# The position chain of a CoPE attention moved one tile ahead in its cycle of four tiles, with three place buffers

## Time and profile before

| what | us |
|---|---|
| median of three runs | 2620.83 |
| the profiled execution | 2621.11 |
| its span on the slowest core | 2619.4 |
| one MATMUL instruction 128x512 f32 into the scores (L1182, L1191; half a sum is two of them) | 0.59 |
| VectorE: adding half a sum (L1462) | 0.69 |
| VectorE: digits to one-hot (L1421), mean | 1.385 |
| VectorE: one pass over 512 columns in `near` (L1399) | 0.70 |
| VectorE: the permuting anchor pass (L1404) | 1.12 |
| ScalarE: keeping the anchor rows (L1291) | 0.60 |
| TensorE busy over the span | 2305.0 (88%) |
| VectorE busy over the span | 1803.8 (69%) |
| GpSimd busy over the span | 1505.8 (57%) |
| ScalarE busy over the span | 1206.6 (46%) |

### The profile page before, as it was taken

One profiled execution on the slowest core, in us unless ns is written; L12 is line 12 of the kernel. 1 busy time (PEld: TensorE's weight loads), 2 busy tenths in 40 slices (PEclk: granted clock), 3 DMA queues, 4 the chain that ended last, 5 costly groups with the idle time before them and its releaser, 6 DMA issues. The chain is left out here.

```text
span 2619.4 us, 35737 instructions; the slowest of 8 cores (2605.1 to 2619.4 us)
## 1 busy us (share of the span) xinstructions
PE 2305.0 (88%) x12144; PEld 1648.0 (63%) x12144; DVE 1803.8 (69%) x3146; ACT 1206.6 (46%) x2046; POOL 1505.8 (57%) x1323
## 2 busy tenths in 40 slices
PE   7785999996935999999999999999999999999864
PEld 3563545553623777777777777777777777777621
DVE  2334444552434888888888888888888888888544
ACT  0241333332124566556655665665566556655210
POOL 0002334320014788878878887888788788878322
PEclk9896999998967999999999999999999999999876
DMA  7432121112412232222322222322223222222051
GB/s 194 97 88 89 56 58 50 56 43 63 117 48 51 47 70 50 48 63 57 55 48 62 60 51 44 74 50 50 62 56 57 48 61 62 51 44 54 3 151 60
DMA packets 491651, 166.98 MB, mean 64 GB/s; under 512 B 417730, under 2 KB 447170, under 8 KB 491470
## 3 DMA queue, kind: packets, MB, share of 16 engines
q1 hardware_dynamic: 473038, 162.60, 26.8%
q10 hardware_dynamic: 18432, 2.11, 0.5%
HBM read 117.14 MB, written 47.45 MB: 63 GB/s over the span
## 5 line engine op out<-in xcount | busy, mean ns | idle before, releaser
L1552 POOL TENSOR_TENSOR c_total<-c_total,c_over 128x384 f32<-128x384 f32 (+3 forms) x896 | 830.3, 927 | 179.1 <-DVE c_over L1455 67.4
L1302 ACT ACTIVATE c_over<-c_place,c_thresholds 128x384 f32<-128x384 f32 (+4 forms) x1024 | 553.5, 607 | 192.0 <-PE c_scoreps L1182 170.7
L1155 PEld LDWEIGHTS c_pickps<-c_table,c_hot 128*128 128x128 f32 x4096 | 490.1, 194 | 113.3 <-issue 67.6
L1155 PE MATMUL c_pickps<-c_table,c_hot 128*128 128x112 f32 x4096 | 497.8, 277 | 40.5 <-DVE c_hot L1421 19.9
L1542 POOL TENSOR_TENSOR c_place<-c_place 128x1024 f32<-128x1024 f32 (+1 forms) x128 | 267.7, 2112 | 150.3 <-DVE c_place L1415 150.3
L1455 DVE TENSOR_TENSOR c_over<-c_over,c_pickps 128x384 f32<-128x384 f32 (+3 forms) x896 | 341.5, 453 | 0.0
L1532 POOL TENSOR_TENSOR c_place<-c_place 128x512 f32<-128x512 f32 x192 | 245.5, 1279 | 49.7 <-ACT c_place L1285 31.0
L1430 DVE COPY_PREDICATED c_pickps<-c_upper,c_pickps 128x256 f32<-128x256 uint32 (+1 forms) x256 | 199.8, 826 | 93.0 <-PE c_pickps L1155 93.0
L694 POOL CAST a_q<-a_q 128x1024 fp32r<-128x1024 f32 x15 | 15.6, 1042 | 430.9 <-DMA a_k<-t_ka 397.6
L676 ACT ACTIVATE a_probs<-a_turnedps 128x1024 f32<-128x1024 f32 x128 | 131.1, 1024 | 283.6 <-PE a_turnedps L570 283.6
L1217 PEld LDWEIGHTS c_softps<-c_v,c_probs 128*128 128x128 f32 x2048 | 248.7, 193 | 9.8 <-issue 1.4
(11 more groups left out here) (213 smaller groups left out, 3344.0 us busy)
## 6 DMA issues: line engine op xcount, KB each, us to landing
c_digits<-t_digits SPq DMA_DIRECT2D x128, 256.0 KB
t_tables<-c_tablesb SPq DMA_DIRECT2D x64, 256.0 KB, 4.2
c_table<-t_tables SPq DMA_DIRECT2D x256, 56.0 KB, 6.2
a_q<-t_qa SPq DMA_DIRECT2D x16, 512.0 KB
a_k<-t_ka SPq DMA_DIRECT2D x16, 512.0 KB
c_q<-t_qb SPq DMA_DIRECT2D x64, 128.0 KB
c_k<-t_kb SPq DMA_DIRECT2D x32, 256.0 KB
t_kb<-m_out SPq DMA_DIRECT2D x16, 256.0 KB, 3.8
```

The costliest lines, as they stand in the source:

```text
L1155: mm = nc.tensor.matmul(pick_ps[:, h // 4, r * 8:(r + 1) * 8, 0:WIDTH], hot[t % 2][:, h, :], table[s][:, t * 16 + h, :, :], start=True, st ...
L1302: nc.scalar.activation(over[x][:, at:at + keys, :], place[s][:, key:key + keys, t * QT:(t + 1) * QT], ACT.Relu, scale=sign, bias=threshold ...
L1552: nc.gpsimd.tensor_tensor(a, a, b, ALU.add).then_inc(s_add, 1)
```

```diff
--- before.py
+++ after.py
-        place = [sb(f"c_place{s}", [128, 8, QUAD]) for s in range(2)]
+        place = [sb(f"c_place{r}", [128, 8, QUAD]) for r in range(3)]
         over = [sb(f"c_over{x}", [128, 24, QT]) for x in range(2)]
-        rounded, anchor = sb("c_rounded", [128, QUAD]), sb("c_anchor", [128, QUAD])
...
-            return (n + 1) % 4 < 2
+            return n % 4 > 0
...
 
                 sp.wait_ge(s_anchorsb, i + 1)
-                sp.dma_start(digit_rows[s].rearrange("t p j -> p t j"), anchor_rows[:, :].rearrange("p (t j) -> p t j", t=4))\
-                    .then_inc(s_digitrows, 16)
+                for t in range(4):
+                    sp.dma_start(digit_rows[s, t].rearrange("(l h) j -> h l j", l=8), anchor_rows[:, t * 128:(t + 1) * 128])\
+                        .then_inc(s_digitrows, 16)
 
...
-                    sp.wait_ge(s_digitrows, 16 * (i + 1))
+                    sp.wait_ge(s_digitrows, 64 * (i + 1))
                 src = digit_rows[s, t].rearrange("(l h) j -> l (h j)", l=8).unsqueeze(1).to_broadcast([8, 16, 2048])
                 sp.dma_start(digits[x][:, :, :], src).then_inc(s_hotload[x], 16)
 
             def step(i, s):
-                load_hot(i, s, 2)
                 load_hot(i, s, 3)
                 if i + 2 < QUADS:
                     load_q(i + 2)
@@ -1068,7 +1067,11 @@
                     load_hot(i + 1, 1 - s, 0)
                     load_hot(i + 1, 1 - s, 1)
                 if i + 2 < QUADS:
-                    send_tables(i + 2, s)
+                    send_table(i + 2, s, 0)
+                if i + 1 < QUADS:
+                    load_hot(i + 1, 1 - s, 2)
+                if i + 2 < QUADS:
+                    send_table(i + 2, s, 1)
                 if i + 1 < QUADS:
                     load_v(i + 1, 1 - s)
 
...
@@ -1102,10 +1108,9 @@
 
                 if n == 0:
                     pe.wait_ge(s_q[i % 3], 32 * (i // 3 + 1))
-                    after(pe, s_gate, 8 * i)
+                    after(pe, s_anchorsb, i)
                 else:
-                    pe.wait_ge(s_tablesb, 2 * i + 1)
-                    after(pe, s_anchorsb, i)
+                    pe.wait_ge(s_gate, 8 * i + 4)
                 for t in range(2):
                     mm = nc.tensor.matmul(gate_ps[:, t * 256:(t + 1) * 256], q[i % 3][:, (2 * n + t) * QT:(2 * n + t + 1) * QT],
                                           knots[:, :, :].rearrange("p a m -> p (a m)"), start=True, stop=True)
@@ -1115,6 +1120,9 @@
 
                 if n == 0:
                     pe.wait_ge(s_k[i // 2 % 2], 32 * (i // 4 + 1))
+                    pe.wait_ge(s_tablesb, 2 * i + 1)
+                elif n == 4:
+                    pe.wait_ge(s_gate, 8 * i + 4)
                     pe.wait_ge(s_tablesb, 2 * i + 2)
                 else:
                     pe.wait_ge(s_gate, 8 * i + n)
...
@@ -1122,21 +1130,20 @@
                 nc.tensor.matmul(gate_ps[:, :], k[i // 2 % 2][:, key * 128:(key + 1) * 128], q[i % 3][:, :], start=True, stop=True)\
                     .then_inc(s_gateps, 1)
 
-            def places(i, s, kept=None):
+            def places(i):
 
                 pe.wait_ge(s_gate, 8 * i + 8)
-                if kept is not None:
-                    pe.wait_ge(s_tablesb, kept)
+                pe.wait_ge(s_chain, LINKS * i + 4)
+                nc.tensor.matmul(gate_ps[:, :], upto[:, :], place[i % 3][:, 4, :], start=True, stop=False)
                 pe.wait_ge(s_chain, LINKS * (i + 1))
-                nc.tensor.matmul(gate_ps[:, :], before[:, :], place[s][:, 7, :], start=True, stop=False)
-                nc.tensor.matmul(gate_ps[:, :], upto[:, :], place[s][:, 4, :], start=False, stop=True).then_inc(s_placeps, 1)
+                nc.tensor.matmul(gate_ps[:, :], before[:, :], place[i % 3][:, 7, :], start=False, stop=True).then_inc(s_placeps, 1)
 
             def turn_anchor(i):
 
-                pe.wait_ge(s_anchor, i + 1)
                 pe.wait_ge(s_edge, 4 * i + 8)
                 for t in range(4):
-                    mm = nc.tensor.transpose(gate_ps[:, t * QT:(t + 1) * QT], anchor[:, t * QT:(t + 1) * QT], ident[:, :])
+                    mm = nc.tensor.transpose(gate_ps[:, t * QT:(t + 1) * QT],
+                                             rounded[:, t * QT:(t + 1) * QT], ident[:, :])
                 mm.then_inc(s_anchorps, 1)
 
             def pick(n, between):
@@ -1221,25 +1228,27 @@
             def step(n):
                 i, s, t, x = where(n)
                 more, most = i + 1 < QUADS, i + 2 < QUADS
-                if t == 3 and more:
-                    turn_anchor(i + 1)
                 if live(n - 2):
                     shift(n - 2)
-                if t == 2 and most:
-                    tables(i + 2, 0)
+                if t == 2 and more:
+                    turn_anchor(i + 1)
                 for at in range(4):
-                    if t < 2 and more:
-                        gates(i + 1, 4 * t + at)
+                    if t == 3 and most:
+                        gates(i + 2, at)
+                    if t == 0 and more:
+                        gates(i + 1, 4 + at)
                     if at == 0 and live(n - 3):
                         values(n - 3)
                     if at < 3 and live(n - 1):
                         (logits, add_start, add_middle)[at](n - 1)
-                    if t == 2 and at == 0 and more:
-                        places(i + 1, 1 - s, 2 * i + 5 if most else None)
+                    if t == 1 and at == 0 and more:
+                        places(i + 1)
+                    if t == 2 and at == 1 and most:
+                        tables(i + 2, 0)
+                if live(n - 1):
+                    add_rest(n - 1)
                 if t == 3 and most:
                     tables(i + 2, 1)
-                if live(n - 1):
-                    add_rest(n - 1)
...
 
                 act.wait_ge(s_gateps, 8 * i + n + 1)
-                nc.scalar.activation(place[s][:, GATE_SLOT[n], :], gate_ps[:, :], ACT.Tanh, scale=0.5).then_inc(s_gate, 1)
-
-            def lift(i, s, n):
...
-                a = place[s][:, 4 * n:4 * n + 4, :]
+                a = place[i % 3][:, 4 * n:4 * n + 4, :]
                 nc.scalar.activation(a, a, ACT.Identity, bias=ones[:, 0:1]).then_inc(s_lift, 1)
 
             def keep_anchor(i):
 
                 act.wait_ge(s_anchorps, i + 1)
-                after(act, s_digitrows, 16 * i)
-                nc.scalar.activation(anchor_rows[:, :], gate_ps[:, :], ACT.Copy).then_inc(s_anchorsb, 1)
+                after(act, s_digitrows, 64 * i)
+                nc.scalar.activation(anchor_rows[:, :], gate_ps[:, :], ACT.Identity, bias=eights[:, 0:1]).then_inc(s_anchorsb, 1)
 
             def past(n, which):
...
@@ -1323,31 +1333,38 @@
                 more, most = i + 1 < QUADS, i + 2 < QUADS
                 if live(n - 4):
                     norm(n - 4)
-                if t == 3 and more:
-                    keep_anchor(i + 1)
                 if live(n - 2):
                     expo(n - 2)
-                if t < 2 and more:
+                if t == 2 and more:
+                    keep_anchor(i + 1)
+                ahead = i + 2 if t == 3 else i + 1
+                gating = t in (0, 3) and ahead < QUADS
+                if gating:
                     for at in range(4):
-                        gate(i + 1, 1 - s, 4 * t + at)
-                        past(n + 1, PAST_AT[at])
-                if t > 1 and most:
-                    keep_table(i + 2, t - 2)
-                if live(n + 1) and not (t < 2 and more):
+                        gate(ahead, (4 if t == 0 else 0) + at)
+                        if at == 3:
+                            lift(ahead, 1 if t == 0 else 0)
+                        if live(n + 1):
+                            past(n + 1, PAST_AT[at])
+                if live(n + 1) and not gating:
                     past(n + 1, range(MIDDLE))
+                    if t == 2 and most:
+                        keep_table(i + 2, 0)
                     past(n + 1, (MIDDLE,))
-                if t < 2 and more:
-                    lift(i + 1, 1 - s, t)
-
-            for n in range(2):
-                keep_table(0, n)
-            for n in range(8):
-                gate(0, 0, n)
-                if n % 4 == 3:
-                    lift(0, 0, n // 4)
-            keep_anchor(0)
-            for n in range(2):
...
@@ -1400,24 +1417,22 @@
                 dve.wait_ge(s_edge, 4 * i + 6)
                 after(dve, s_anchorps, i)
                 nc.vector.tensor_scalar(rounded[:, :], gate_ps[:, :], 2.0 * NPOS - 6.0, EIGHTS, ALU.min, ALU.add).then_inc(s_edge, 1)
+
+            def near_rest(i, s):
+
                 dve.wait_ge(s_edge, 4 * i + 7)
-                nc.vector.tensor_scalar(anchor[:, :].rearrange("p (t l h) -> p t h l", t=4, l=8),
-                                        rounded[:, :].rearrange("p (t h l) -> p t h l", t=4, l=8), EIGHTS, None, ALU.subtract).then_inc(s_anchor, 1)
```

(146 more changed lines are left out.)

19 lines of the change are left out of this document (12 added, 7 removed).

## The result

The changed kernel took 2698.76 us in the median of four runs (2691.86 to 2733.66). Against the kernel before, on the same chips, the ratio is 1.0273, with a 95% interval from 1.0223 to 1.0323: it is slower by 2.7%.

The account below looks back on a forecast made before the run. The prediction took a quad as 51.3 us, with TensorE busy for 49.51 and VectorE for 44.48. Tile gains of 1.9 us less a 0.5 us wait gave 1.4 for each of 32 quads, 45 us: 2576 us, range 2535 to 2625.

Parts of the forecast that it names:

- The old slow tile gains about 0.9 us, to 15.2: Tile with `places` and `near`, moved from t = 2 to t = 1: 15.2 us instead of 16.1, 0.9 less.
- The tile with two compares falls from 12.6 to 11.6 us: Old t = 3: loses its second compare and half a sum on TensorE (1.2), VectorE's added half costs 0.69; 11.6 us.
- VectorE waits half a microsecond for the digits in t = 2: Digits wanted one compare after the anchor is kept; four write issues instead of one add 1.1 us, VectorE waits 0.5.
- A wait costs what it lasts: Unwritten in the forecast: VectorE's 0.5 us wait in t = 2 is charged to the quad at just that length.
- The other side: Digits hold VectorE 3 us every t = 2, t = 1 takes 16: quad 52.5 us, kernel 2660; over 2% slower: 0.08.
- The sum: Per quad 1.9 us less, 0.5 given back to the wait: net 1.4 for 32 quads, 45 us, so 2576 us.

## Why the prediction was wrong

The kernel works off each quad of 512 queries in four tiles, t = 0 to 3. The main cause of the measured outcome: the digits of the next quad, which come through DRAM, reach VectorE too late for the compare that the change puts into t = 2. VectorE waits 2.20 us for them on average and its compare then runs 0.7 us long. In 146 of 232 quads TensorE stands idle behind it for 2.5 us or more (up to 5.9), and it is then granted a lower clock in t = 3 (mean 0.70 over one such tile). With only the compare moved back to t = 3 the kernel took 0.980 of the time of the kernel before, where the change as made took 1.027; with the read of the digits freed from its wait, and the compare left in t = 2, it took 0.973.

Step by step:

- *The old slow tile gains about 0.9 us, to 15.2.* Right in direction, sized too small: the tile with `places` and `near` went from 16.14 to 14.2 us. In the quads shown the pairs of matmuls in it took 1.07 and 1.13 us with 0.40 of idle time, where they had taken 2.05 and 1.62 with 1.29, and the clock of that tile was 1.00 instead of 0.89. I had allowed half a microsecond for the faster pair, and it was 1.5. The anchor pass that leaves VectorE had been priced at 1.12 us; over all quads of the kernel before it took 0.88 on average.
- *The tile with two compares falls from 12.6 to 11.6 us.* It took 12.13 us in the 73 quads with the shortest t = 2, which still waited 1.1 us for the digits, and 11.68 on average in a run whose digits were not waited for. In the changed kernel as a whole it took 14.58, because of the clock.
- *VectorE waits half a microsecond for the digits in t = 2.* This is the step that failed. It measured 2.20 us, plus 0.7 for the longer compare. I had added three further issues (1.1 us) to an old way of 2.56 us from the write's issue to the read's, 3.66 in all. In the quads with short table loads this came out at 3.80, but by luck: 2.56 was one long case where the average was 2.04, and the three issues cost 1.9 us, not 1.1 (with one write instead of four the way was 1.89 in these quads). Even there VectorE waited 1.26 us, as the sum had no term for the way from the read's issue to the compare, which took 4.3 us. In the other quads a key load had stretched the table loads to 22 us, the writes came just behind them, the way from write to read was 5.06 us and the wait 3.22. With one write instead of four the kernel took 1.0095 of the time before. With half of the table loads left out it took 1.0046, and without the key loads behind the second head 1.0056.
- *A wait costs what it lasts.* Not written, but the sum rests on it, and it is the larger error. The averages of t = 2 and t = 3 stand 1.84 and 2.90 us above those of the kernel whose digits are not waited for (11.84 and 11.68): more than half of the loss lies in the tile after the wait. Twelve needless matmuls, which kept TensorE at work for 1.66 us of that wait, brought t = 3 from 14.58 to 13.09 us and the kernel to 1.0126 of the time before. In one slow tile of the changed kernel, right behind 2.83 us of idle time, the granted clock was 0.54 for 11.1 us (near the level of 1.2 GHz), and in the quick quads it was 1.00 (2.4 GHz). The Trainium skill, page "TensorE: Matmul & The Clock Gate", Part 1, says that the array's clock is throttled by default and released by activity. The trace agrees, with 0.54 behind the idle time and 1.00 for the last 5.8 us of that tile.
- *The other side.* The case that I gave 2660 us for had the digits hold VectorE for 3 us in every quad, and TensorE slow behind `places`. The first half came true in about every second quad. The second did not: the low clock moved to the tile behind the late compare. A slower kernel, with 8 chances in 100, was rated far too low, though SyncE's queue was in the trace: in every second quad it has 22 us of table loads, which ended 12 us before a write that was to come a tile sooner.
- *The sum.* I had 1.9 us less for a quad before the wait. With the digits of the quad before, which are not waited for, a quad took 49.01 us instead of 51.44, 2.4 less. So the gain was there, and larger than forecast; the lateness turned it into a loss of 2.3 us (53.74).

## What to carry to other kernels

When a chain with a way through DRAM is moved forward, the arrival of its data has to be worked out against its new consumer in the worst quad, not the usual one: what else is in the same queue then, and what that queue's issue takes. A wait in front of a TensorE that is otherwise nearly always busy may cost twice its length, through the clock: here a mean wait of 2.20 us stood against 4.7 us for a quad. So a consumer is best placed with slack, and the same change with one compare moved a tile back was 2.0% faster than the kernel before (1.4 to 2.5%) instead of 2.7% slower. Where another engine can hold the consumer, lateness is paid in steps: t = 2 took under 12.0 us with waits of up to 1.37 us, and 14.0 to 14.6 with waits from 1.38 to 3.83. Two kinds of quads in alternation are missed by an average over the span; lengths of tiles, one by one, show them.

## What the runs showed of the hardware that was not expected

- The issue of eight loads of 56 KB in small pieces took 13 us, and 22 us where two loads of the keys (256 KB) stood just ahead of them in the queue. Without the key loads it took 13.2 us on average and 15.8 at most.
- The write of the digits (64 KB) took 0.38 us of issue as one DMA on an idle queue, 2.49 us as four, and as one DMA just behind the long table loads 2.18 us in one quad and 1.34 on average.
- A VectorE compare of 128x2048 took 1.28 us, and 3.17 us when a GpSimd operation had begun 0.25 us before it. Of 161 compares that began during such an operation, 148 ended 1.1 us after it, with lengths from 1.3 to 3.4 us. With that GpSimd operation left out the compare took 1.29 us on average over the kernel.
- TensorE ran at a mean clock of 0.70 for a tile of 16.9 us behind an idle time of 2.83 us, and at 1.00 when 1.66 us of matmuls without use had left 1.44 us of it. All 146 tiles t = 3 of over 15 us had an idle time of 2.5 us or more ahead of them.
